# A weight chunk order for eight cores: four chunks ahead of the keys, two pairs quantised in the head, context read by halves of its keys

### What is the reference?

```python
x = x + xattn(layernorm(x), ctx, Wq, bq, Wk, bk)      # 257 keys per sequence, fp32, values = ctx itself
x = x + attn(layernorm(x), int4 weights with group scales)  # 32 heads, 8 kv heads, rope, causal
x = x + ffn(layernorm(x), w_gate, w_up, w_down)       # x to 6-bit, weights to 4-bit block floats of 32

def mx_quant(x, mbits):                # per block of 32 along the contraction
    amax = max(abs(block)); scale = exp2(floor(log2(amax)) - 2)
    return quant_elem(block / scale, mbits) * scale
```

### Which lines change?

Chunks 0 and 1 are loaded ahead of `WqT`, and 2 and 3 ahead of the keys. Chunk 4 comes right behind the context, 5 after piece 0, 6 on after piece 3. `SQ` lies between the two halves of the keys, `SO` behind them. The context comes as (tile, half of the keys) with a semaphore each, and `attend` waits for a half at a time. On VectorE `ff_scales(1)` and `ff_floor(1)` stand ahead of the softmax of the head, `ff_rounded(1)` behind it, `ff_capped(1)` and `ff_last(1)` behind the first tile's normalisation, and the zero points of pieces 2 and 3 at steps 2 and 4. ScalarE reads chunks 2 and 3 between the outputs of the two projections of the head. GpSimd loads pieces 2 and 3 behind the roots, and 4 and 5 in the projection.

```diff
@@ -226,7 +226,7 @@
          x2_tr, x2_ready, ff_size, ff_step, identb_ready,
          x3_ready, x_step, x_scaled, x_clip, x_ready, xq_tr, xq_ready, g_done, g_silu, inter_ready,
          i_step, i_scaled, last_scaled, i_clip, i_ready, last_ready, i_tr, z_ready, d_done, y_ready) = [sem(n) for n in names.split()]
-        ctx_in = [sem(f"ctx_in{b}") for b in range(B)]
+        ctx_in = [[sem(f"ctx_in{T}_{h}") for h in range(KH)] for T in range(NT)]
         keys_in = [sem(f"keys_in{T}") for T in range(NT)]
         piece_in = [sem(f"piece_in{k}") for k in range(SLOTS)]
         piece_ready = [sem(f"piece_ready{k}") for k in range(SLOTS)]
@@ -300,17 +300,17 @@
         SCORES_HEAD = {4: 3}
         CONTEXT_HEAD = {3: (2, 0), 6: (2, 1), 11: (3, 0), 17: (3, 1)}
         SOFTMAX_1_HEAD, EXP_HEAD, SOFTMAX_2_HEAD = {5: 3}, {7: 3}, {8: 3}
-        POINT_STEP = {2: 4, 5: 5, 8: 6, 10: 7, 12: 8, 14: 9, 16: 10, 18: 11, 21: 12, 23: 13, 25: 14}
-
-        LOAD_UNIT = {2: 6, 4: 7, **{2 * i - 10: i for i in range(SLOTS, 17)}, 23: 17}
+        POINT_STEP = {2: 2, 4: 3, 6: 4, 8: 5, 9: 6, 10: 7, 12: 8, 14: 9, 16: 10, 18: 11, 21: 12, 23: 13, 25: 14}
+
+        LOAD_UNIT = {1: 4, 2: 5, 4: 6, 5: 7, **{2 * i - 10: i for i in range(SLOTS, 17)}, 23: 17}
         POINT_HEAD = {2: 15, 7: 16, 14: 17, 18: 18, 23: 19}
 
 
 
 
-        FF_SIZE_STEP = {2: 4, 3: 5, 6: 6, 8: 7, 15: 8, 19: 9}
-        FF_SCALE_STEP, FF_FLOOR_STEP, FF_ROUND_STEP = {4: 2, 11: 3, 23: 4}, {5: 2, 13: 3}, {0: 1, 7: 2, 16: 3}
-        FF_CAP_STEP, FF_LAST_STEP = {1: 1, 8: 2, 17: 3}, {1: 1, 9: 2, 17: 3}
+        FF_SIZE_STEP = {1: 4, 2: 5, 5: 6, 6: 7, 15: 8, 17: 9}
+        FF_SCALE_STEP, FF_FLOOR_STEP, FF_ROUND_STEP = {2: 2, 7: 3, 23: 4}, {3: 2, 8: 3}, {4: 2, 10: 3}
+        FF_CAP_STEP, FF_LAST_STEP = {5: 2, 11: 3}, {5: 2, 11: 3}
         FF_SIZE_HEAD = {7: 10, 9: 11}
         FF_FLOOR_HEAD, FF_ROUND_HEAD, FF_CAP_HEAD, FF_LAST_HEAD = {0: 4, 16: 5}, {1: 4, 19: 5}, {4: 4, 22: 5}, {9: 4, 24: 5}
         FF_SCALE_HEAD = {13: 5}
@@ -354,31 +354,37 @@
                 sp.wait_ge(ff_step, FF_STEPS * (c // 2 + 1))
                 sp.dma_start_transpose(dst, FM[:, c // 2, c % 2 * FF_CHUNK:(c % 2 + 1) * FF_CHUNK]).then_inc(ff_turned, 16)
 
-            def load_ctx(b):
-                sp.dma_start(CN[:, b], ctx[b, 0:KH * P, :].rearrange("(h p) d -> p h d", p=P)).then_inc(ctx_in[b], 16)
+            def load_ctx(T, h, half):
+                b = QB * T + 2 * half
+                sp.dma_start(CN[:, b:b + 2, h], ctx[b:b + 2, h * P:(h + 1) * P, :].rearrange("b p d -> p b d")).then_inc(ctx_in[T][h], 16)
             def load_keys(b):
                 sp.dma_start(THT[:, b], ctx_t[b]).then_inc(keys_in[b // QB], 16)
             sp.dma_start(X[:], x.rearrange("(t p) d -> p t d", p=P)).then_inc(x_in, 16)
             sp.dma_start(CT[:], consts).then_inc(consts_in, 16)
+            load_ff(0)
+            load_ff(1)
             sp.dma_start(WqT, wq_t.rearrange("(k p) d -> p k d", p=P)).then_inc(wq_in, 16)
-            load_ff(0)
             sp.dma_start(bqS, bq).then_inc(bias_in, 16)
             sp.dma_start(bkS, bk).then_inc(bias_in, 16)
             sp.dma_start(Wk, wk.rearrange("(k p) d -> p k d", p=P)).then_inc(wk_in, 16)
-            load_ff(1)
-            for b in range(B):
+            load_ff(2)
+            load_ff(3)
+            for b in range(QB):
                 load_keys(b)
             sp.dma_start(SQ[:], s_qkv).then_inc(scales_in, 16)
+            for b in range(QB, B):
+                load_keys(b)
             sp.dma_start(SO[:], s_o).then_inc(scales_in, 16)
             sp.dma_start(CL[0:B], ctx[:, KH * P, :]).then_inc(last_in, 16)
-            for b in range(QB):
-                load_ctx(b)
-            load_ff(2)
-            load_ff(3)
-            for b in range(QB, B):
-                load_ctx(b)
+            for T in range(NT):
+                for h in range(KH):
+                    load_ctx(T, h, 0)
+                    load_ctx(T, h, 1)
+            load_ff(4)
+            sp.wait_ge(piece_in[0], 16)
+            load_ff(5)
             sp.wait_ge(piece_in[3], 16)
-            for c in range(FF_SLOTS, NFF):
+            for c in range(6, NFF):
                 load_ff(c)
             sp.wait_ge(s_done, NT * PAIRS)
             for c in range(NFF):
@@ -443,10 +449,9 @@
                 pe.wait_ge(pt_ready, T + 1)
                 pe.wait_ge(qb_ready, 1)
                 pe.wait_ge(last_in, 16)
-                for j in range(QB):
-                    pe.wait_ge(ctx_in[QB * T + j], 16)
                 pe.matmul(ps[:, AV_BANK[T]], PTX[0:B, T, KH * P:KH * P + P], CL[0:B], start=True, stop=False, skip_group_check=True)
                 for h in range(KH):
+                    pe.wait_ge(ctx_in[T][h], 32)
                     for j in range(QB):
                         mm = pe.matmul(ps[S * j:S * (j + 1), AV_BANK[T]], PTX[:, T, h * P + S * j:h * P + S * (j + 1)],
                                        CN[:, QB * T + j, h], start=False, stop=(h == KH - 1), skip_group_check=True)
@@ -765,24 +770,25 @@
             ff_capped(0)
             ff_last(0)
             ratios()
+            ff_scales(1)
+            ff_floor(1)
             v.wait_ge(qb_done, 1)
             v.tensor_copy(qb, ps[:, QB_BANK, 400:400 + NT]).then_inc(qb_ready, 1)
             softmax_x(0)
             finish_x(0)
             softmax_x(1)
             finish_x(1)
-            ff_scales(1)
+            ff_rounded(1)
             residual_x(0)
             ln_apply(2, 0, x1n_ready)
+            ff_capped(1)
+            ff_last(1)
+            x1_low(0)
             residual_x(1)
-            x1_low(0)
             ln_apply(3, 1, x1n_ready)
             zero_point(0)
             x1_low(1)
             zero_point(1)
-            ff_floor(1)
-            zero_point(2)
-            zero_point(3)
 
 
             def heads(ap):
@@ -995,9 +1001,12 @@
             ff_sizes(1)
             act.wait_ge(bias_in, 32)
             for m in range(KC):
+                if m == 2:
+                    ff_sizes(2)
                 act.wait_ge(qt_done, m // 2 * 2 + 2)
                 act.activation(QT[:, m], ps[:, m // 2, m % 2 * TOK:(m % 2 + 1) * TOK], ACT.Identity,
                                bias=bqS[:, m:m + 1]).then_inc(qt_ready, 1)
+            ff_sizes(3)
             for m in range(KC):
                 act.wait_ge(qp_done, m // 2 * 2 + 2)
                 act.activation(QP[:, m], ps[:, 2 + m // 2, m % 2 * TOK:(m % 2 + 1) * TOK], ACT.Copy).then_inc(qp_ready, 1)
@@ -1019,8 +1028,6 @@
             exp_x(0)
             p_turned(0)
             exp_x(1)
-            ff_sizes(2)
-            ff_sizes(3)
             p_turned(1)
             x1_high(0)
             x1_high(1)
@@ -1147,15 +1154,13 @@
             po.wait_ge(consts_in, 16)
             root(0)
             root(1)
-            po.wait_ge(ctx_in[5], 16)
+            po.wait_ge(ctx_in[1][0], 32)
             load_piece(0)
             load_piece(1)
+            root(2)
+            root(3)
             load_piece(2)
             load_piece(3)
-            root(2)
-            root(3)
-            load_piece(4)
-            load_piece(5)
 
             def load_after(i, u, g):
```

### What does the profiler show before the change?

How to read it: one execution, slowest core, us unless ns; L and a number is a source line. 1 busy time by engine, 2 the same in 40 slices (tenths; PEclk the granted TensorE clock), 3 DMA queues, 4 the chain that set the end, 5 groups by cost and what they waited for, 6 DMA issues and landing times.

```text
span 254.9 us, 4198 instructions; the slowest of 8 cores (246.5 to 254.9 us)
## 1 busy us (share of the span) xinstructions
PE 174.8 (69%) x1604; PEld 113.7 (45%) x1606; DVE 197.3 (77%) x327; ACT 151.5 (59%) x361; POOL 25.4 (10%) x40
## 2 busy tenths in 40 slices
PE   0595953884802869887877589686877969809954
PEld 0484921122401536654645357465545646604422
DVE  1305996658572799999999992899996999688993
ACT  2124203302607999899969974883699969801431
POOL 0100000312100000000000000000000000000770
PEclk9999995676775697999999968779799979956999
DMA  6899999689999567546395405850999000500002
GB/s 134 270 319 338 324 320 308 224 120 158 177 218 339 79 103 247 89 75 101 62 296 89 84 3 87 152 93 8 187 207 170 3 0 11 106 0 0 0 0 85
DMA packets 27587, 35.60 MB, mean 140 GB/s; under 512 B 18472, under 2 KB 18856, under 8 KB 27568
## 3 DMA queue, kind: packets, MB, share of 16 engines
q1 hardware_dynamic: 24688, 24.85, 34.2%
q0 software_dynamic: 2880, 10.49, 25.3%
HBM read 40.97 MB, written 0.52 MB: 163 GB/s over the span
## 4 chain that ended last, share of the span: by engine, by line
DVE 35%; DMA 17%; ACT 17%; SPq 12%; PE 10%; issue 5%; POOL 2%; POOLq 1%; DVEq 0%
ACT ps L1033 8%; DMA region<-ctx 7%; DMA WR<-pieces 7%; DVE region L809 4%; DMA FA<-ff 4%; SPq L358 4%; DVE FI L691 4%; PE ps L552 3%; SPq L360 3%; ACT region L1048 3%; ACT ps L1095 2%; PE ps L505 2%; SPq L372 2%; DVE WR L705 2%; DVE ps L884 2%
## 5 line engine op out<-in xcount | busy, mean ns | idle before, releaser
L479 PE MATMUL ps<-lnT,WR 128*128 128x256 f16 x384 | 59.5, 302 | 31.8 <-ACT ps L1033 27.0
L1033 ACT ACTIVATE ps<-ps,RQ 128x256 f32<-128x256 f32 x144 | 58.9, 629 | 3.4 <-PE ps L479 3.3
L479 PEld LDWEIGHTS ps<-lnT,WR 128*128 128x128 f16 x384 | 36.0, 106 | 54.0 <-ACT ps L1033 45.5
L552 PE MATMUL ps<-region,WR 128*128 128x256 f16 x256 | 36.1, 293 | 9.1 <-DVE ps L884 6.3
L1095 ACT ACTIVATE ps<-ps,RO 128x256 f32<-128x256 f32 x90 | 34.9, 531 | 8.2 <-PE ps L552 7.8
L552 PEld LDWEIGHTS ps<-region,WR 128*128 128x128 f16 x256 | 24.8, 104 | 19.7 <-issue 11.6
L1048 ACT ACTIVATE region<-ps,SQ 128x256 f32<-128x256 f32 x48 | 23.9, 635 | 9.5 <-PE ps L479 9.5
L987 ACT ACTIVATE FT<-FA 128x1408 bf16<-128x1408 bf16 x12 | 17.8, 1484 | 18.0 <-DMA FA<-ff 18.0
L1145 POOL DMA_DIRECT2D WR<-pieces x20 | 11.5, 576 | 141.2 <-PE ps L479 100.3
L809 DVE TENSOR_TENSOR region<-region,CT 128x512 f32<-128x512 f32 x32 | 20.4, 681 | 4.7 <-ACT region L1048 4.7
L691 DVE TENSOR_TENSOR FI<-FA,FI 128x1408 f16<-128x1408 f32 x12 | 18.9, 1618 | 0.1
(11 more groups left out here) (107 smaller groups left out, 256.5 us busy)
## 6 DMA issues: line engine op xcount, KB each, us to landing
WR<-pieces POOLq DMA_DIRECT2D x20, 512.0 KB, 6.2
FA<-ff SPq DMA_DIRECT2D x12, 704.0 KB, 11.7
region<-ctx_t SPq DMA_DIRECT2D x8, 514.0 KB, 16.7
region<-ctx SPq DMA_DIRECT2D x8, 512.0 KB, 16.4
WR<-wq_t SPq DMA_DIRECT2D x1, 1024.0 KB, 8.8
WR<-wk SPq DMA_DIRECT2D x1, 1024.0 KB, 13.6
X<-x SPq DMA_DIRECT2D x1, 512.0 KB, 4.4
out<-region SPq DMA_DIRECT2D x2, 256.0 KB, 2.1
```

Of the source, the lines that this page charges most:

```text
L479: mm = pe.matmul(ps[:, PROJECT_BANK[b], m * TOK:(m + 1) * TOK], w, lnT[:, z, g], start=(g == 0 and m == 0 and z == 0), stop=(z == 1), skip ...
L552: mm = pe.matmul(ps[:, bank, n % 2 * TOK:(n % 2 + 1) * TOK], w, CX[:, z, h], start=(h < 2 and n % 2 == 0 and z == 0), stop=(z == 1), skip_ ...
L1033: ins = act.activation(at, at, ACT.Identity, scale=RQ[:, g, 2 * u + m:2 * u + m + 1])
```

### How long did it take before?

| | |
|---|---|
| time, median of 3 runs | 257.03 us (256.66 to 259.91) |
| the profiled execution, its own time | 256.73 us |
| its span on the slowest core | 254.9 us |
| spans of the 8 cores | 246.5 to 254.9 us |
| busy: TensorE, VectorE, ScalarE, GpSimd | 69%, 77%, 59%, 10% |
| DMA: moved, mean rate | 35.60 MB, 140 GB/s |
| longest entries of the chain that ended last | ScalarE L1033 8%, DMA of context 7%, DMA of pieces 7%, DMA of chunks 4% |

### What was predicted before the run?

Up to 60 us the kernel was taken as bound by transfers, behind that by the order of the weight work. Minus 10, plus 1.5, plus 4.5 made about minus 4 us: 253 us, range 247 to 259.

### Faster or slower?

Slower: a run takes 3.6% more time than it did.

The change makes the kernel slower: 265.04 us median of 4 runs (264.31 to 266.45) against 258.12 us for the kernel before, run beside it (256.66 to 259.91). The ratio is 1.036, 95% interval 1.029 to 1.043; it is taken from undisturbed runs alone, so it isn't the quotient of the two medians. The profiled execution took 266.45 us, with spans of 256.2 to 264.7 us on the eight cores.

What follows compares the result with a forecast made beforehand.

Steps and rivals of the forecast that it cites:

- the start of the head's softmax: VectorE in the head: ff_scales(1) and ff_floor(1), some 6.5 us, come first, so the softmax moves from 39.76 to near 46 us.
- The head's delay: Head: attention over the context follows its transfer, so projection starts at about 65.5 us instead of 60.85, plus 4.5 us.
- What the forecast said of the transfers: Head's loads: Wq and the keys land about 4 us later, while the end of the context stays near 50 us.
- The stall at chunk 4: ScalarE at step 2, TensorE idle 11.88 us: nearly all goes, minus 10 us, perhaps 1.5 us back as shorter later waits.
- Nearly full until 140 us in either kernel and the gain is carried on: Behind step 4: VectorE is nearly full until 140 us in either kernel, so the earlier gain is kept.
- The side named as the strongest danger: Later softmax and pair 1 delay projection 9 us, slow transfers cost 6 us more: about 262 us; slower by over 2%: 0.13.

### Why was the prediction wrong?

The forecast was 253 us, within 247 to 259; it came out at 265.04 us, against 258.12 us for the kernel before beside it.

**The main cause, and the step that failed.** The forecast took the start of the head's softmax as the old start plus the 6.5 us of pair 1, and put the wait for the output scales `SO` at nothing without a reason. The change puts the load of `SO` behind all keys, while VectorE must have `SO` for the ratios of scales, and the ratios stand ahead of the head's softmax in its fixed order. After the change VectorE idles 9.6 to 11.1 us on every core for these 64 KB. Two experiments show that this wait is the cause: with the loads of `SQ` and `SO` alone moved ahead of the keys the kernel took 254.3 us, and with no load moved but the ratios put behind the softmax 253.45 us. Of the 10 us that the mean core lost, each gives back more than all (12.1 and 10.7 us by the mean span of the profiled executions). The mistake lay in asking only how much later the large transfers land, and not which small one is waited for. In the kernel before `SO` was issued at 13.87 us and landed 19.8 us later, at 33.7, and VectorE came to it at 34.43 us, without a wait:

```profile
13.87 5.32 SPq L372 DMA_DIRECT2D SO<-s_o  x1
34.43 0.35 DVE L749 TENSOR_TENSOR zero<-SQ 128x192 f32<-128x192 f32 x1
```

The order was already tight, and hidden, as chunk 1 came late and VectorE with it. The change brought VectorE to it 7.6 us sooner and `SO` 4.2 us later (37.9 us), on the slowest core of each kernel. The ratios wait for `SQ` and `SO` together, though `SQ`, which they read first, had landed at 30.4 us; a separate wait for each was not tried.

**The head's delay, forecast at plus 4.5 us, was plus 11.9 us.** This is the start of the projection, in the mean of the eight cores (60.7 us before, 72.6 after). The forecast had the softmax near 46 us, from the 6.5 us of pair 1 ahead of it. It started at 49.4 us in the mean, 10.5 us later than before, and that has three parts: VectorE came to the ratios 6.7 us sooner, since chunks 0 and 1 were loaded first, waited 10.5 us for `SO`, and then spent 6.7 us more between ratios and softmax, which is pair 1. The forecast had only the last part, and its size was right. Without the wait the first and the last cancel: with the two scales loaded early the softmax starts at 38.7 us (38.8 before) and the projection at 60.8 us (60.7 before), with pair 1 still ahead of the softmax. Putting pair 1 behind the softmax, with `SO` left late, gave only 262.87 us. What the forecast said of the transfers held: the last keys landed 5 us later (forecast about 4) and the end of the context stayed near 50 us (51.2 before, 50.4 after, slowest cores).

**The stall at chunk 4, forecast at minus 8.5 us net, was minus 6.0 us.** This is the time from the start of the projection to its first output, which the wait of ScalarE for feed-forward chunk 4 lengthened. The mechanism held: chunk 4 requested right behind the context removes the wait. The size was read from the slowest core, whose 10.13 us wait of ScalarE is the longest of eight; the eight waits for chunk 4 run from 3.14 to 10.13 us and have a mean of 6.6:

```profile
78.36 1.38 ACT L987 ACTIVATE FT<-FA 128x1408 bf16<-128x1408 bf16 x1 [10.13 <-DMA FA<-ff]
```

With chunks 4 and 5 early alone, the kernel before went from 257.55 to 251.66 us, 5.9 us. The core with the longest wait was also the slowest, but whether the one made the other is not shown: the core with the second longest, 9.46 us, ended at 251.1 us, near the mean of 250.5.

**"Nearly full until 140 us in either kernel and the gain is carried on" was wrong by 3.3 us.** This is what the stretch from output 0 to output 8 of the projection grew by. VectorE was busy for 25.3 of its 29.3 us before and for 31.8 of 32.6 us after, in the mean. The new tables put pairs 2 and 3 into steps 2 to 11 ahead of the zero points of pieces (VectorE's conversion of a piece of int4 weights, which TensorE needs), and TensorE waits for those pieces, 5.8 us on the slowest core. One of them lay landed at 78.0 us, and its zero point ran at 87.79 us: VectorE idled 9.0 us ahead of it for another input, again because of its fixed order. With the old tables for pairs 2 and 3 alone the kernel took 261.87 us, and in this stretch 4.0 us came back (28.5 us instead of 32.6). A full engine doesn't carry a gain on if the change puts more work into just those steps.

In sum, for the mean core of the profiled executions: plus 11.9 us to the start of the projection, minus 6.0 to its first output, plus 3.3 to output 8, plus 0.8 behind it, which makes plus 10.0 us, where minus 4 was forecast.

**The side named as the strongest danger** was a projection 9 us late plus 6 us of slow transfers of chunk 5 and pieces 2 and 3, 262 us. The first half came about and was larger, but for another reason; the second did not. Pieces 2 and 3 were requested at 71.05 us on the slowest core, and TensorE waited for zero points that stood behind other work, while no zero point waited for a transfer on any core.

What stays open: with both corrections, the two scales loaded ahead of the keys and the old tables, the kernel took 249.0 us, some 2.7 us less than the kernel before with chunks 4 and 5 early. Which part of the rest of the change (context by halves, pair 1 in the head, the other order of chunks) brings that was not isolated.

### What carries over to other kernels?

When a load is moved behind others, look up its first reader and what stands behind that reader on the same in-order engine; its size says nothing of what it can hold up. When a change frees an engine earlier, list every input that it will now reach sooner, the ones that cost nothing before included. And size a stall by all cores, not only by the one that the profile shows: here the slowest core had 10.13 us, the mean of the eight was 6.6, and the gain was 5.9.

### What did the runs show of the hardware?

The load of `SO`, 64 KB, took 17.14 us from issue to landing after the change, about as long as the 514 KB key loads issued ahead of it (16.7 us in the median). With the scales ahead of all keys it still took 14.3 us, behind chunks and weights issued before it; it landed sooner mainly because it was issued at 11.44 us and not at 20.71. The Trainium skill, "DMA: Bandwidth & Descriptors", section "Queues, rings and completion order", says that on each DMA engine descriptors are consumed in ring order; these traces agree with it: a small load pays for the bytes queued before it.

In the kernel after, TensorE idled 12.37 us ahead of the attention over the context, and its granted clock on the slowest core fell in that pause and was 0.50, the 1.2 GHz level, from 50 to 74.30 us. The 16 matmuls of the second tile over the context (L456) took 3.64 us there. In the run with the scales ahead of the keys the pause was 2.34 us; the clock was 0.50 behind it too, but was back at 1.00 from 50 to 56 us, and the same matmuls took 1.92 us. The Trainium skill, "TensorE: Matmul & The Clock Gate", section "Part 1: The HAM clock gate", says that the throttled state is the default and activity releases it. The trace agrees on the pause, and on the release only in part: in the kernel after, TensorE was busy for all of 56 to 60 us and of 64 to 67 us, and the granted clock of both stretches stayed at 0.50, so here the measurement decides.

What this clock cost was not isolated. From softmax to projection the kernel after took only 1.4 us longer than the kernel before, whose first tile's 16 matmuls had taken 3.64 us as well. And a higher clock did not bring the projection forward by itself: with the ratios behind the softmax three of the four groups of 8 matmuls over the context took 1.07 us and one 1.94 us, yet the projection started at 62.5 us, later than with the scales ahead (60.8). There the first residual followed VectorE's ratios and rounding without a wait for TensorE.
